# Edge sort with bf16 counts, edge indices made inside other stages, and message sides that alternate by group

**Trace summary.** The page is one execution under the profiler, slowest core; times in us unless marked ns, Lnnn a source line. Parts: engine busy times, 40 slices in busy tenths (PEclk is TensorE's granted clock), DMA queues, the critical chain, the costliest instruction groups (busy, mean ns, idle before and its releaser), DMA issues. The chain is left out here.

```text
span 3237.8 us, 37921 instructions
## 1 busy us (share of the span) xinstructions
PE 2556.9 (79%) x11615; PEld 2006.3 (62%) x11615; DVE 1953.3 (60%) x4430; ACT 1211.3 (37%) x2007; POOL 941.4 (29%) x941
## 2 busy tenths in 40 slices
PE   7557999994999994333599957896688389993999
PEld 4426888883888872331377726775456178882887
DVE  4646556554544446885588706675666267642887
ACT  2063444442334331665455531111212043442554
POOL 0132111105500002204222143222843245552433
PEclk9678999997999995657799978998798699996999
DMA  3175555537666643886677488896654456775774
GB/s 137 41 252 183 191 172 182 171 112 259 226 243 232 222 150 113 312 303 220 236 234 233 150 276 277 277 312 211 216 129 95 104 179 206 207 129 134 245 251 160
DMA packets 258381, 646.38 MB, mean 200 GB/s; under 512 B 28671, under 2 KB 31941, under 8 KB 245168
## 3 DMA queue, kind: packets, MB, share of 16 engines
q1 hardware_dynamic: 157044, 353.76, 31.4%
q0 software_dynamic: 60400, 168.04, 20.4%
q10 hardware_dynamic: 40800, 122.89, 9.8%
HBM read 380.71 MB, written 263.89 MB: 199 GB/s over the span
## 5 line engine op out<-in xcount | busy, mean ns | idle before, releaser
L154 PE MATMUL down_ps<-down_zh,down_wl 128*128 128x512 f32 (+1 forms) x640 | 250.5, 391 | 42.4 <-DVE down_zl L1390 42.4
L154 PE MATMUL gcn_rps<-gcn_wh,gcn_al 128*128 128x512 f32 x632 | 251.4, 398 | 10.4 <-DVE gcn_al L1620 10.3
L154 PE MATMUL up_yps<-up_ah,up_wl 128*128 128x512 f32 (+1 forms) x640 | 249.3, 389 | 1.4 <-DVE up_al L1132 1.4
L155 PE MATMUL down_ps<-down_zl,down_wh 128*128 128x512 f32 (+1 forms) x640 | 250.3, 391 | 0.0
L156 PE MATMUL down_ps<-down_zh,down_wh 128*128 128x512 f32 (+1 forms) x640 | 250.2, 391 | 0.0
L156 PE MATMUL up_yps<-up_ah,up_wh 128*128 128x512 f32 (+1 forms) x640 | 248.0, 388 | 0.0
L156 PE MATMUL gcn_rps<-gcn_wh,gcn_ah 128*128 128x512 f32 x632 | 247.0, 391 | 0.0
L155 PE MATMUL gcn_rps<-gcn_wl,gcn_ah 128*128 128x512 f32 x632 | 246.8, 391 | 0.0
L155 PE MATMUL up_yps<-up_al,up_wh 128*128 128x512 f32 (+1 forms) x640 | 246.0, 384 | 0.0
L1383 DVE CAST down_zh<-down_z 128x512 fp32r<-128x512 f32 (+1 forms) x160 | 69.2, 432 | 244.7 <-PE down_ps L156 223.5
L1904 PE MATMUL path_total<-path_term,ident 128*128 128x256 f32 x640 | 151.3, 397 | 60.7 <-DVE path_term L1844 60.5
(11 more groups left out here) (428 smaller groups left out, 6562.9 us busy)
## 6 DMA issues: line engine op xcount, KB each, us to landing
y<-up_y ACTq DMA_DIRECT2D x38, 1024.0 KB, 3.9
down_z<-y SPq DMA_DIRECT2D x19, 2048.0 KB
sides<-down_const SPq DMA_DIRECT2D x20, 1024.0 KB
seg_a<-gcnseg_out SPq DMA_DIRECT2D x20, 1024.0 KB, 5.9
msg_attr<-attr_sorted SPq DMA_DIRECT2D x20, 1024.0 KB, 7.1
up_x<-in_x SPq DMA_DIRECT2D x19, 1024.0 KB, 5.5
y<-down_y ACTq DMA_DIRECT2D x19, 1024.0 KB, 4.6
out_x<-in_x SPq DMA_DIRECT2D x19, 1024.0 KB, 8.1
```

The lines of the kernel that those rows point to most:

```text
L154: nc.tensor.matmul(out, wl, ah, start=first, stop=False)
L155: nc.tensor.matmul(out, wh, al, start=False, stop=False)
```

**Old kernel.**

| what | value |
|---|---|
| median of 3 runs | 3227.47 us (3226.67 to 3228.75) |
| the profiled execution's own time, and its span | 3239.47 us, 3237.8 us |
| PE, DVE, ACT, POOL busy | 79%, 60%, 37%, 29% of the span |
| sort stage, 0 to 143.7 us | PE busy 106.5, DVE 87.4, granted clock 0.86 |
| first segment sum, 143.7 to 245 us | PE busy 47.8, DVE 44.2, ACT 55.9 |
| `index_sources`, 1221.6 to 1272.8 us | PE busy 25.8, DVE 36.3 |
| path stage, 2243 to 2546 us | PE busy 219.0, DVE 182.4 |
| message stage, 2580 to 2950 us | PE busy 313.9, DVE 203.3, POOL 190.8 |

**Task.**

```python
# layer 2: products of segments of an edge's source row and of its attributes
contrib = coeffs * x1[:, i1, :] * x2[:, i2, :]        # x1 = h[src], x2 = edge_attr
edge_out = zeros.at[:, i3, :].add(contrib)
out = zeros.at[dst].add(edge_out)
# layer 3: two segment means and a dense layer
h_out = segment_mean(h[src] - edge_attr, dst)         # side 0
h_in  = segment_mean(h[dst] - edge_attr, src)         # side 1
z = concat(h @ WS.T, h_out @ WO.T + h_in @ WI.T) @ mlp.T
```

**Change tried.** In the sort, the counts and the payload are split into two bf16 parts each, the rank work runs in two halves, and the folds are cut into pieces that stand between the steps of the ranking on PE. What follows the ordering (the matrices `same`, the node lists, the cut rows) leaves the sort and is done in the first `sum_segments`. `index_sources` is deleted; its work is done by DVE inside `gin_down`, with a row of keys broadcast through DRAM instead of diagonal matrix products. In the path stage the statistics of the next groups stand earlier, and ACT takes their roots between its copies. In the message stage groups of side 0 and side 1 alternate, and all means are added to the table in one chain: four tiles at a time for side 0, two for side 1. The diff, cut to its core:

```diff
--- before.py
+++ after.py
@@ sort_edges
+        payload = sb("payload", [P, 2, 3, ET], BF16)
...
-                pl.wait_ge(ended, 1)
-                pl.wait_ge(tab_stored, 16)
-                nc.gpsimd.indirect_dma_start(out=cut_tab[:], out_offset=None, in_=t.tab,
-                                             in_offset=bass.IndirectOffsetOnAxis(ap=end_i[:, 0:1], axis=0)).then_inc(cut_got, 16)
...
+                def fold(first, last):
+                    for i in range(first, last):
+                        n, c = i // DC, i % DC
+                        if c == 0:
+                            pe.wait_ge(w_loaded[n], 16)
+                        if i >= 3:
+                            pe.wait_ge(taken, i - 2)
+                        for j in range(DC):
+                            mm = nc.tensor.matmul(bank(i + 1)[:], weights[:, n % 2, j, c * P:(c + 1) * P], mlp_t[:, (DC if n else 0) + j, :], start=j == 0, stop=j == DC - 1)
+                        mm.then_inc(produced, 1)
...
+                def pick(first, last):
+                    for four in range(first, last):
+                        if four >= 4:
+                            pe.wait_ge(ranked, 4 * (four - 3) + 8)
+                        for j in range(4):
+                            tile = 4 * four + j
+                            place = psum[four % 4][:, j * P:(j + 1) * P]
+                            nc.tensor.matmul(place, hit[:, tile * P:(tile + 1) * P], count_high[:, :, tile], start=True, stop=False)
+                            mm = nc.tensor.matmul(place, hit[:, tile * P:(tile + 1) * P], count_low[:, :, tile], start=False, stop=True)
+                        mm.then_inc(picked, 1)
...
-                        mm = nc.tensor.matmul(bank(i)[:], weights[:, n % 2, j, c * P:(c + 1) * P], mlp_t[:, (DC if n else 0) + j, :], start=j == 0, stop=j == DC - 1)
...
+                fold(0, 2)
+                pe.wait_ge(summed, 1)
+                fold(2, 4)
+                for half in range(2):
+                    pe.wait_ge(lows_made, half + 1)
+                    pick(5 * half, 5 * half + 5)
+                fold(4, 6)
+                arrange(0)
+                fold(6, 8)
+                arrange(1).then_inc(arranged, 1)
+                fold(8, 10)
...
-                nc.tensor.matmul(psum[2][:, 0:ET], shift[:], keyx[:, 0:ET], start=True, stop=False)
-                nc.tensor.matmul(psum[2][:, 0:ET], wrap[:], keyx[:, 1:ET + 1], start=False, stop=True).then_inc(shifted, 1)
-                for four in range(ET // 4):
-                    pe.wait_ge(diagd, four + 1)
-                    if four >= 2:
-                        pe.wait_ge(same_made, four - 1)
-                    nc.tensor.matmul(psum[four % 2][:], t.ones[:], diag[:, four % 2].rearrange("p a b -> p (a b)"), start=True, stop=True).then_inc(spread, 1)
...
+                fold(10, 12)
...
+                    nc.scalar.copy(count_high[:, :, tiles], count[:, :, tiles]).then_inc(highs_made, 1)
...
+                    nc.vector.tensor_tensor(count_low[:, :, tiles], count[:, :, tiles], count_high[:, :, tiles], ALU.subtract).then_inc(lows_made, 1)
...
+                v.wait_ge(tied, ET + 8)
+                for half in range(2):
+                    tiles = slice(half * ET // 2, (half + 1) * ET // 2)
+                    for tile in range(half * ET // 2, (half + 1) * ET // 2):
+                        v.wait_ge(picked, tile // 4 + 1)
+                        v.wait_ge(ranked, tile + 1)
+                        nc.vector.scalar_tensor_tensor(scratch[:, tile % 8, :], psum[tile // 4 % 4][:, tile % 4 * P:(tile % 4 + 1) * P], 1.0, hot_lo[:, tile, :],
+                                                       ALU.mult, ALU.mult, accum_out=upto[:, tile:tile + 1]).then_inc(ranked, 1)
+                    v.wait_ge(ranked, (half + 1) * ET // 2 + 8)
+                    link(nc.vector.scalar_tensor_tensor(rank[:, tiles], upto[:, tiles], -1.0, tie[:, tiles], ALU.add, ALU.subtract))
+                    link(nc.vector.tensor_copy(rank_i[:, tiles], rank[:, tiles]))
+                    link(nc.vector.tensor_scalar(place_hi[:, tiles], rank_i[:, tiles], 7, None, ALU.logical_shift_right))
+                    link(nc.vector.tensor_scalar(place_lo[:, tiles], rank_i[:, tiles], P - 1, None, ALU.bitwise_and))
+                    link(nc.vector.tensor_copy(place_hi_f[:, tiles], place_hi[:, tiles]))
+                    link(nc.vector.tensor_copy(place_lo_f[:, tiles], place_lo[:, tiles]))
+                    link(nc.vector.tensor_tensor(at_hi[:, tiles], t.rowiota_b[:, 0:ET].rearrange("p (o n) -> p o n", o=1).to_broadcast([P, ET // 2, ET]),
+                                                 place_hi_f[:, tiles].rearrange("p (t o) -> p t o", o=1).to_broadcast([P, ET // 2, ET]), ALU.is_equal))
+                    for c in range(6):
+                        nc.vector.tensor_tensor(values[:, tiles, c], at_hi[:, tiles], payload[:, c // 3, c % 3, tiles].rearrange("p (t o) -> p t o", o=1).to_broadcast([P, ET // 2, ET]), ALU.mult)
+                    nc.vector.tensor_tensor(at_lo[:, tiles], t.rowiota_b[:].rearrange("p (o n) -> p o n", o=1).to_broadcast([P, ET // 2, P]),
...
-                for four in range(ET // 4 + 1):
-                    if four < ET // 4:
-                        if four >= 2:
-                            v.wait_ge(spread, four - 1)
-                        keys_of = keyx[:, 4 * four:4 * four + 4].rearrange("p (t o) -> p t o", o=1).to_broadcast([P, 4, P])
-                        nc.vector.tensor_tensor(diag[:, four % 2], t.ident[:].rearrange("p (o n) -> p o n", o=1).to_broadcast([P, 4, P]), keys_of, ALU.mult).then_inc(diagd, 1)
-                    if four:
-                        v.wait_ge(spread, four)
-                        keys_of = keyx[:, 4 * four - 4:4 * four].rearrange("p (t o) -> p t o", o=1).to_broadcast([P, 4, P])
-                        nc.vector.tensor_tensor(t.same[0][:, 4 * four - 4:4 * four, :], psum[(four - 1) % 2][:].rearrange("p (t n) -> p t n", n=P), keys_of, ALU.is_equal).then_inc(same_made, 1)
...
@@ index helpers (new), called by the first sum_segments
+def index_spread(nc, pe, t, x, g, psum):
+    pe.wait_ge(x.diagd, g + 1)
+    if g:
+        pe.wait_ge(x.same_made, g)
+    nc.tensor.matmul(psum[:], t.ones[:], x.diag[:, g % 2].rearrange("p a b -> p (a b)"), start=True, stop=True).then_inc(x.spread, 1)
...
+def index_diagonals(nc, v, t, x, g):
+    if g >= 2:
+        v.wait_ge(x.spread, g - 1)
+    nc.vector.tensor_tensor(x.diag[:, g % 2], t.ident[:].rearrange("p (o n) -> p o n", o=1).to_broadcast([P, GT, P]), index_keys(t, x, g), ALU.mult).then_inc(x.diagd, 1)
...
+def index_same(nc, v, t, x, g, psum):
+    v.wait_ge(x.spread, g + 1)
+    nc.vector.tensor_tensor(t.same[0][:, GT * g:GT * g + GT, :], psum[:].rearrange("p (t n) -> p t n", n=P), index_keys(t, x, g), ALU.is_equal).then_inc(x.same_made, 1)
...
+def index_nodes(nc, v, t, x, psum):
+    def link(ins):
+        index_link(v, x, ins)
+    v.wait_ge(x.made, 2)
+    v.wait_ge(x.end_spread, 1)
...
@@ sum_segments
-def sum_segments(nc, t, rows, table, name, normed, times=None):
+def sum_segments(nc, t, rows, table, name, normed, times=None, first=False):
...
+                if first:
+                    index_masks(nc, pl, index)
...
+                    def start(g, par, i):
+                        if first:
+                            nc.vector.tensor_copy(index.keyx[:, 0:ET], t.keyf[:]).then_inc(index.keyed, 1)
+                            v.wait_ge(index.keyed, 1)
+                            for early in range(3):
+                                index_diagonals(nc, v, t, index, early)
+                                if early:
+                                    index_same(nc, v, t, index, early - 1, psum[6])
+                            index_ends_vector(nc, v, t, index, psum[7])
+                        coefficients(g, par, i)
+                    def body(g, par, i, nxt):
+                        if nxt:
+                            coefficients(*nxt)
+                        if first and g + 3 < EG:
+                            index_diagonals(nc, v, t, index, g + 3)
+                        if first and g + 2 < EG:
+                            index_same(nc, v, t, index, g + 2, psum[6])
+                    edge_groups(v, start, body)
+                    if first:
+                        index_nodes(nc, v, t, index, psum[7])
...
+                    if first and g + 2 < EG:
+                        index_spread(nc, pe, t, index, g + 2, psum[6])
...
@@ sources helpers (new), called by gin_down; index_sources (about 130 lines) is deleted
+def source_row_copies(sp, t, x):
+    sp.wait_ge(x.row_made, 1)
+    sp.dma_start(t.source_row.rearrange("o (t p) -> (o t) p", p=P), x.turned[:]).then_inc(x.row_kept, 16)
+    sp.wait_ge(x.row_kept, 16)
+    sp.dma_start(x.row[:], t.source_row.to_broadcast([P, EP])).then_inc(x.row_got, 16)
...
+def source_compare(nc, v, t, x, four):
```

(140 more changed lines are left out.)

555 lines of the change are left out of this document (255 added, 300 removed).

**Predicted.** Stages end in barriers, so each saves what its own last chain loses: sort 26, sources 42, path 10 and messages 8 make 86 us less, 3141 us, with 8 chances in 10 for 3112 to 3172.

**Effect.** The edit saved 3.2% of the run time.

The changed kernel took 3124.65 us (median of 4 runs, 3119.58 to 3130.17) against 3228.11 us for the kernel before (4 runs, 3226.67 to 3230.25). The ratio is 0.9679, with a 95% interval of 0.9659 to 0.9699: 103 us less. The profiled execution took 3130.17 us by its own time.

The account below looks back on a forecast made before the run.

Parts of the forecast that it names:

- Sources: predicted 42: Sources' stage between two others: 42.3 us there and about 3 to leave, about 4 remaining behind the product, 42 saved.
- some 45 us of comparisons fit under PE: Down product: DVE waits 1.8 us for PE at nearly every slice, so some 45 us of comparisons should fit.
- The rival, that they stall PE for all their time: Down product: comparisons stall PE for all their 45 us; part of the slower case near 3245 us; slower given 0.02.
- 42.3 and 3 less 4: Sources: 42.3 us between stages and about 3 to leave; about 4 for counts, shares and a store remain.
- Sort: predicted 26: Sort: 30 us less from an earlier end, minus about 4 for masks and start-up in the segment sum.
- The forecast end near 113 us: Sort: PE ends the stage with a fold, a copy and a store, near 113 us instead of 143.7.
- the picks wait only for the scan of the counts: Sort: picks wait only for the scan, so DVE's 31.3 us idle before the first pick leaves the chain.
- forecast to cost 4 in the segment sum: First segment sum: masks and start-up cost about 4 us, taken off the sort's 30.
- Path: predicted 10: Path stage: PE waits 18.0 us for terms at batch ends; 10 us of it taken back.
- Messages: predicted 8: Message stage: the long tail of additions goes, but both limits lie close together, so only 8 us less.
- the chain of additions, about 29 us for two groups: Message stage: about 13 us for two pairs, 11 for four tiles, with eight gathers some 29, about PE's need.
- The forecast's worst case, about 3245 us: Whole kernel: comparisons stall PE 45 us, sort keeps its old end, longer addition chain costs 15; slower given 0.02.

**Why the prediction was mostly right, and where its sizes were off.**

**The main cause.** The kernel is faster by 103 us because work that stood alone between stages, or held up their ends, now runs under other work. The largest part is the work on the edges' sources. It had a stretch of its own, 62.6 us from the last statistics of the down product to the first of the next stage; now DVE does its comparisons inside the down product and the stretch is 18.1 us, 44.5 less. With that stage alone put back, the stretch was 62.4 us again and the kernel took 3172.23 us, ratio 0.9797 (0.9781 to 0.9813) instead of 0.9679 (0.9659 to 0.9699). The difference is 0.0118 of that run's 3236.8 us for the kernel before, or 38 us; by the ends of the two intervals it is 27 to 50, so the 44.5 fits. The rest is in the sort (22.0 us), the path (about 13 to 20) and the messages (17 to 23).

**Sources: predicted 42, measured 44.5.** The step was that some 45 us of comparisons fit under PE, as DVE waits for PE at nearly every slice of that product. That held, though the work was 31 us and not 45: DVE's busy time in the up and down product rose by 31 us, from 504.0 to 534.9, and the stretch went from 963.1 to 964.0 us; with the comparisons taken out again it was 965.6, and in four more runs that keep them 961.2 to 962.2. The rival, that they stall PE for all their time, falls. 2.6 us of source work stay behind the product, where about 4 were forecast. The forecast's own terms, 42.3 and 3 less 4, give 41 and not 42.

**Sort: predicted 26, measured 21.4** (22.0 earlier, 0.6 given back in the segment sum). The forecast end near 113 us was 9 too early. The mechanism was right in the main: the picks no longer wait 31.3 us for the folds, 20.0 us of index work leave the stage, and PE then ends it with a fold. What missed is the step that the picks wait only for the scan of the counts. They also wait for the split of the counts into two bf16 parts, which the forecast put at nothing: with f32 counts instead the sort ended 5.3 us earlier, while the picks took no more time. The other 3.7 of the 9 us were not separated by any run. The folds themselves were rightly said not to be removed: with all folds ahead of the picks again, DVE waited 28.1 us, yet the sort was only 8.8 us longer. The totals of these two runs cannot be told from that of the full change (ratios 0.9664 and 0.9691), so the 5.3 and the 8.8 are read from the start of the next stage. The other 13 us of the 22.0 (22.0 - 8.8) are a remainder: the index work that left, less the split and whatever else changed. That work was forecast to cost 4 in the segment sum and cost 0.6: DVE's busy time there rose from 45.4 to 61.7 us of about 104, while the forty gathers took 59.0 us from the first to the last, against 58.5 before.

**Path: predicted 10, measured 19.8 between the two profiles, 13 with the old order put back.** The step was that PE gets back part of 18.0 us of waits for terms at the starts of batches. It was right in mechanism: the waits were 6.0, 7.0 and 7.3 us with the old order put back, and the batch starts have none or under 1 us with the new one. The size was too small twice. The 18.0 us were counted only from 2350 us on and left out a wait of 5.75 us at 2337; behind the stage's first term PE waited 24.0 us for terms before (60.5 in the whole stage less 36.5 for the first) and 7.9 after (43.4 less 35.5). And 16.1 us of these waits came back, not about half. PE was also busy for 4.8 us less, at a granted clock of 0.86 against 0.82. Up to 6 of the 19.8 us may vary between profiles of the same code.

**Messages: predicted 8, measured 16.8, and 22 to 23 with the old turn put back.** By that run it is the term most too small; the same old order took 368.0 and 374.1 us in two profiles, the new one 351.2 to 352.9 in five. It was reasoned from the chain of additions, about 29 us for two groups, near PE's need. That part was nearly right: one round of two groups takes 30.7 us (first additions at 2539.11 and 2569.83), of which POOL is at work from 2539.1 to 2565.9, and in the middle of the stage PE is busy for 231.0 of 231.0 us. The tail was named but given too little weight. In the old turn eight pairs of additions, some 8 us each, are left for the last 66 us, and three or four of them follow the last product (27.8 us to the last rows, 32.2 with the old turn put back); now 17.5 us. PE's products also end earlier (333.7 us after the stage's first gather instead of 340.3), it seems mostly because PE waits less for DVE's splits and for buffers to be emptied (4.3 us instead of 9.9).

**The sum.** 86 us forecast, 103 by the medians and 109.4 between the two profiled executions; of the latter 7.7 lie in code that was not changed. The four terms came to 44.5 + 21.4 + 19.8 + 16.8 = 102.5. The error of the forecast is thus in the sizes of path and messages, about 19 us too little together, and 2.5 too little in the sources, partly offset by 5 too much in the sort. The forecast's worst case, about 3245 us, comes out only if the path saves nothing as well, which it did not say; with the path's 10 it is about 3235.

**What to carry to other kernels.**

Look first for work that stands alone between two stages, and for an engine that waits at every step of the neighbouring stage: here 31 us of DVE work moved into such waits and cost nothing that can be measured. A serial chain whose links wait for a landing should end with its producer, so spread it over the whole stage and count what is left behind the last product. And moving work that the same engine must still do before the stage ends gives back most of the wait that it removes: 28 us of waiting were worth 8.8.

**What the runs showed of the hardware that was not expected.**

**bf16 did not make the picks faster.** A pick of 128 columns over 80 rows in bf16 starts every 0.267 us, and a tile needs two, 0.53 us; one in f32 takes 0.52 us per tile. Both stood at a granted clock of 0.50, the 1.2 GHz level, but for the first 2 us of the f32 ones (0.77). The clock seems to matter little to them: in the kernel before, the f32 picks left 16 records in 3.5 us at 1.00 and 21 in 5.0 us at 0.50, 0.22 and 0.24 us each. Each pick reads every 40th element of its moving operand, the one that streams through PE. The arranging product reads 240 contiguous columns of bf16. It takes 2.21 us for 20 at 1.00, 0.11 each, and 4.19 us at 0.51 with all folds ahead of the picks, 0.21 each; before, 40 products of 120 f32 columns took 11.5 us, 0.29 each, at a mean of 0.79. So the change of type gained something there, but a good part of the 0.18 us is the clock. The Trainium skill, "Advanced Engine Details and Errata", section "SBUF Cachelines", says that reads which go to another 16-byte line each time are slowed. The trace agrees in so far as at the lower level 240 contiguous columns take less time than 128 columns at a step of 40, 0.21 against 0.267 us; the step alone was not tried.

**The clock fell in the middle of gapless work.** In the kernel before the granted clock was 1.00 through the folds and at the start of the picks (80.5 to 84 us), 0.84 from 84 to 87, and 0.50 from there to the picks' end at 100.7, while PE's records cover every microsecond (length, then busy time and count of PE, PEld, DVE, ACT and POOL, granted clock):

```profile
80.50:84.00 3.50, 3.50 (x16) 2.96 (x15) 0.93 (x8) 0.00 (x0) 0.00 (x0) 1.00 0.00 0
84.00:87.00 3.00, 3.00 (x14) 2.69 (x13) 1.23 (x11) 0.00 (x0) 0.00 (x0) 0.84 0.00 0
87.00:90.00 3.00, 3.00 (x13) 3.00 (x13) 1.58 (x16) 0.00 (x0) 0.00 (x0) 0.50 0.00 0
```

In the kernel after it fell during 4.2 us of waiting for the split, stayed at 0.50 through the 19.1 us of picks, and was 1.00 again from 86 us, under the folds. The Trainium skill, "TensorE: Matmul & The Clock Gate", section "What's actually happening", says that activity releases the throttle; by these rows a PE that is busy throughout in the records can still stand at the lower level, and the measurement decides.

**bf16 helps DVE only in some forms.** A mask product of 512 bf16 elements takes 0.41 us, the comparison of 512 f32 elements 0.69 (in the run with the sources' stage put back); but 2560 bf16 elements compared with a value held constant along each row of 128 take 2.82 us, 1.10 ns each (in f32 before, 1280 in 1.49 us, 1.16 ns each). The Trainium skill, "VectorE: DVE Perf Modes", section "What auto-detection actually checks", wants every tensor 16 bits wide with step 1 for two results per cycle; the trace agrees. It fits that placing the edges in bf16 parts, with twice the values, bought DVE nothing: its three kinds of operation took 18.6 us in the two halves together (11.0 + 5.6 + 2.0), against 12.8 us before (5.3 + 5.7 + 1.8).
